# VectorE forms the rope products of the first and third attention straight from the PSUM bank

## The diff under test

In the first and third attention VectorE reads the bank itself: one product with the cosines over 128 partitions, and two products with the sines over 64 partitions each, which read one half of the bank and write the other half of `rot2`. ScalarE's three copies and GpSimd's two products are gone; GpSimd's sum stays in its slot and waits for VectorE's last product, as does the next use of the bank.

```diff
--- before.py
+++ after.py
@@ -95,8 +95,8 @@
 
 
 
-AT_FFN = dict(q_cos=-46, q_sin=-43, q_full=-42, q_hi=-41, q_rest=-40, q_mid=-39, q_lo=-38, q_save=-37,
-              k_cos=-37, k_sin=-36, k_full=-35, k_hi=-34, k_rest=-33, k_mid=-32, k_lo=-30, k_save=-29)
+AT_FFN = dict(q_full=-42, q_hi=-41, q_rest=-40, q_mid=-39, q_lo=-38, q_save=-37,
+              k_full=-35, k_hi=-34, k_rest=-33, k_mid=-32, k_lo=-30, k_save=-29)
 AT_MLA = dict(q_full=-48, q_hi=-47, q_rest=-46, q_mid=-45, q_lo=-44, q_save=-43,
               k_full=-44, k_hi=-43, k_rest=-42, k_mid=-41, k_lo=-40, k_save=-39,
               r_full=-41, r_hi=-40, r_rest=-39, r_mid=-38, r_lo=-37, r_save=-36)
@@ -361,7 +361,7 @@
                   "k_mid k_lo k_saved v_ready v_taken stack_in0 stack_in1 q_full k_full max_ready max_taken mT_ready mT_taken m_in0 "
                   "m_in1 st_ready exp_done masked pv_ready av_taken avT_ready normed norm_link hT_ready hT_taken "
                   "o_ready o_taken resid_in stored ln_link ln_root ")
-        FFN_ONLY = ("y_ready y_saved q_taken q_turned q_cos q_sin k_taken k_turned k_cos k_sin lat_ready lat_taken lat_link lat_root lat_normed "
+        FFN_ONLY = ("y_ready y_saved q_taken k_taken lat_ready lat_taken lat_link lat_root lat_normed "
                     "lT_ready lT_taken half_in halved route_link route_root n2_ready n2T_ready n2T_taken lg_ready choose_link "
                     "rank_ready rank_link scattered rows_zero")
         MLA_ONLY = "ra_ready r_cos r_sin r_full r_hi r_rest r_mid r_lo r_saved"
@@ -773,25 +773,16 @@
                             normalise(lat, raw, lmv, lrs[:, 0, :], s["lat_normed"])
 
                     if s["ffn"]:
-                        for name in "qk":
-                            if now := due(s, t, par, slot, at[name + "_cos"]):
-                                pool.wait_ge(s[name + "_turned"], now[0] + 1)
-                                pool.tensor_tensor(rot1[:, :], rot1[:, :], const("fcos"), ALU.mult).then_inc(s[name + "_cos"], 1)
-                            if now := due(s, t, par, slot, at[name + "_sin"]):
-                                pool.wait_ge(s[name + "_turned"], now[0] + 1)
-                                pool.tensor_tensor(rot2[:, :], rot2[:, :], const("fsin"), ALU.mult).then_inc(s[name + "_sin"], 1)
                         if now := due(s, t, par, slot, at["q_full"]):
                             b, _ = now
-                            pool.wait_ge(s["q_cos"], b + 1)
-                            pool.wait_ge(s["q_sin"], b + 1)
+                            pool.wait_ge(s["q_taken"], b + 1)
                             if some(b):
                                 pool.wait_ge(s["k_hi"], b)
                                 pool.wait_ge(s["k_rest"], b)
                             pool.tensor_tensor(full[:, :], rot1[:, :], rot2[:, :], ALU.add).then_inc(s["q_full"], 1)
                         if now := due(s, t, par, slot, at["k_full"]):
                             b, _ = now
-                            pool.wait_ge(s["k_cos"], b + 1)
-                            pool.wait_ge(s["k_sin"], b + 1)
+                            pool.wait_ge(s["k_taken"], b + 1)
                             pool.wait_ge(s["q_rest"], b + 1)
                             pool.tensor_tensor(full[:, :], rot1[:, :], rot2[:, :], ALU.add).then_inc(s["k_full"], 1)
                     elif now := due(s, t, par, slot, at["r_full"]):
@@ -926,17 +917,6 @@
                         act.wait_ge(s["r_hi"], b)
                         act.wait_ge(s["r_rest"], b)
                     act.activation(full[:, :], ps_mix[:, :], ACT.Copy).then_inc(s[use + "_full"], 1)
-                if use in ("q", "k") and s["ffn"]:
-                    act.wait_ge(s[use + "_ready"], b + 1)
-                    if use == "k":
-                        act.wait_ge(s["q_full"], b + 1)
-                    elif some(b):
-                        act.wait_ge(s["k_full"], b)
-                    half = P // 2
-                    act.activation(rot1[:, :], ps_mix[:, :], ACT.Copy).then_inc(s[use + "_taken"], 1)
-                    act.wait_ge(s[use + "_taken"], b + 1)
-                    act.activation(rot2[0:half, :], rot1[half:P, :], ACT.Copy)
-                    act.activation(rot2[half:P, :], rot1[0:half, :], ACT.Copy).then_inc(s[use + "_turned"], 1)
                 if use == "lat":
                     act.wait_ge(s["lat_ready"], b + 1)
                     if some(b):
@@ -1486,6 +1466,16 @@
             def mix(use, b, par):
 
                 R = slice(0, 2 * ROPE)
+                if use in ("q", "k") and s["ffn"]:
+                    half = P // 2
+                    dve.wait_ge(s[use + "_ready"], b + 1)
+                    if use == "k":
+                        dve.wait_ge(s["q_full"], b + 1)
+                    elif some(b):
+                        dve.wait_ge(s["k_full"], b)
+                    dve.tensor_tensor(rot1[:, :], ps_mix[:, :], const("fcos"), ALU.mult)
+                    dve.tensor_tensor(rot2[0:half, :], ps_mix[half:P, :], const("fsin", half), ALU.mult)
+                    dve.tensor_tensor(rot2[half:P, :], ps_mix[0:half, :], const("fsin")[half:P, :], ALU.mult).then_inc(s[use + "_taken"], 1)
                 if use == "rope":
                     dve.wait_ge(s["ra_ready"], b + 1)
                     if some(b):
```

## What the kernel has to compute

```python
x = x + 0.5 * _L0_ffn_ref(_layernorm(x), ...)   # first attention, first experts
x = x + _L0_attn_ref(_layernorm(x), ...)        # second attention
x = x + 0.5 * _L0_ffn_ref(_layernorm(x), ...)   # third attention, second experts

def apply_rope(x):                    # on q and on k in the first and third attention
    ang = pos * inv_freq
    sin, cos = jnp.sin(ang), jnp.cos(ang)
    x1, x2 = x[..., :half], x[..., half:]
    return jnp.concatenate([x1 * cos - x2 * sin, x1 * sin + x2 * cos], axis=-1)

def mla_attention(x, ...):            # 16 heads of 8
    q = x @ Wq.T
    latent = layernorm(x @ Wdkv.T)    # 64 wide
    k, v = latent @ Wuk.T, latent @ Wuv.T
    q, k = apply_rope(q), apply_rope(k)
    scores = where(causal, q k^T / sqrt(8), -inf)
    return (softmax(scores) @ v) @ Wo.T
```

## Baseline

| what | value |
|---|---|
| time, median of 3 runs | 2626.8 us (2622.66 to 2629.09) |
| profiled execution: its own time, its span | 2625.12 us, 2622.7 us |
| TensorE busy (matmul) | 2366.6 us, 90% |
| VectorE busy | 1812.2 us, 69% |
| ScalarE busy | 1730.0 us, 66% |
| GpSimd busy | 1780.1 us, 68% |
| chain that ended last | PE 62%, DVE 10%, issue 9%, ACT 6%, DMA 4%, POOL 3% |
| TensorE idle before chunks of the maxima, until VectorE took an earlier one | 70.7 us |
| TensorE idle before the scores, until ScalarE's exponentials | 42.8 us |

### Profiler output for the unedited kernel

The page is one execution under the profiler, slowest core; times in us unless marked ns, Lnnn a source line. Parts: engine busy times, 40 slices in busy tenths (PEclk is TensorE's granted clock), DMA queues, the critical chain, the costliest instruction groups (busy, mean ns, idle before and its releaser), DMA issues.

```text
span 2622.7 us, 60667 instructions
## 1 busy us (share of the span) xinstructions
PE 2366.6 (90%) x18299; PEld 1320.0 (50%) x18363; DVE 1812.2 (69%) x7946; ACT 1730.0 (66%) x2872; POOL 1780.1 (68%) x2141
## 2 busy tenths in 40 slices
PE   2899999999989889999999999988999999999898
PEld 1344444444448764544545445444444444444597
DVE  4788888888843357667777677767888888888232
ACT  2477777778756545556565655656777777777665
POOL 7679898989545654445445445556889898984465
PEclk9999999999989998999999999998999999999899
DMA  2243434333333364655646656423343443432342
GB/s 77 73 95 81 103 87 99 92 92 93 79 102 98 109 149 106 132 121 112 136 106 130 125 110 132 104 49 80 79 100 93 93 93 91 102 78 62 119 122 77
DMA packets 221731, 261.22 MB, mean 100 GB/s; under 512 B 25428, under 2 KB 193306, under 8 KB 211936
## 3 DMA queue, kind: packets, MB, share of 16 engines
q1 hardware_dynamic: 208432, 226.96, 38.3%
q0 software_dynamic: 12544, 29.47, 3.3%
q10 hardware_dynamic: 432, 0.92, 0.1%
HBM read 173.54 MB, written 84.49 MB: 98 GB/s over the span
## 4 chain that ended last, share of the span: by engine, by line
PE 62%; DVE 10%; issue 9%; ACT 6%; DMA 4%; SPq 3%; POOL 3%; DVEq 0%; POOLq 0%; ACTq 0%
PE ps_pv L1277 14%; PE ps_max L1255 13%; PE ps_scores L1237 11%; DVE masked L1534 7%; PE ps_mix L1150 5%; PE ps_mix L1156 4%; PE ps_scores L1324 4%; PE ps_scores L1334 4%; PE ps_scores L1240 3%; DMA qstack<-mT 3%; PE ps_mix L1146 3%; ACT probs L911 3%; SPq L571 1%; ACT rot L936 1%; SPq L556 1%
## 5 line engine op out<-in xcount | busy, mean ns | idle before, releaser
L1534 DVE CUSTOM_DVE_ANT_0 masked<-ps_max,con 128x512 bf16<-128x512 f32 (+3 forms) x3072 | 1395.5, 487 | 469.9 <-PE ps_max L1255 446.0
L911 ACT ACTIVATE probs<-ps_scores 128x1024 f32<-128x1024 f32 x960 | 972.0, 1019 | 406.8 <-PE ps_scores L1240 234.2
L1255 PE MATMUL ps_max<-kstack,qstack 112*128 112x512 bf16 (+3 forms) x3072 | 772.7, 307 | 76.5 <-DVE mx L1534 70.7
L702 POOL TENSOR_SCALAR_AFFINE_SELECT probs<-probs 128x512 f32<-128x512 f32 x768 | 477.9, 637 | 403.2 <-ACT probs L911 401.4
L1237 PE MATMUL ps_scores<-qstack,kstack 113*128 113x512 bf16 (+3 forms) x3072 | 673.1, 301 | 58.9 <-ACT probs L911 42.8
L1277 PE MATMUL ps_pv<-probs,vones 128*18 128x512 f32 (+3 forms) x6144 | 529.8, 440 | 11.3 <-POOL probs L702 11.3
L1255 PEld LDWEIGHTS ps_max<-kstack,qstack 112*128 112x128 bf16 x3072 | 259.8, 99 | 541.8 <-DVE mx L1534 396.9
L1237 PEld LDWEIGHTS ps_scores<-qstack,kstack 113*128 113x128 bf16 x3072 | 281.0, 98 | 208.1 <-ACT probs L911 45.3
L1534 DVE DVE_READ_ACCUMULATOR2_ANT mx<- 128x1 f32 x3072 | 253.2, 82 | 0.4
L1240 PE MATMUL ps_scores<-qrope,krope 128*128 128x384 bf16 (+3 forms) x960 | 247.7, 295 | 0.0
L1277 PEld LDWEIGHTS ps_pv<-probs,vones 128*18 128x18 f32 x6144 | 123.3, 97 | 239.9 <-issue 200.3
(11 more groups left out here) (157 smaller groups left out, 3057.5 us busy)
## 6 DMA issues: line engine op xcount, KB each, us to landing
kstack<-k_dram SPq DMA_DIRECT2D x576, 64.0 KB
tok<-sorted_dram SPq DMA_DIRECT2D x76, 257.0 KB, 2.8
q_dram<-qparts SPq DMA_DIRECT2D x48, 384.0 KB, 2.6
k_dram<-kparts SPq DMA_DIRECT2D x48, 384.0 KB, 2.6
qstack<-q_dram SPq DMA_DIRECT2D x96, 192.0 KB
qstack<-r_dram SPq DMA_DIRECT2D x64, 256.0 KB
kstack<-r_dram SPq DMA_DIRECT2D x64, 256.0 KB
qstack<-q_dram SPq DMA_DIRECT2D x96, 128.0 KB
```

Source lines behind the costliest of these rows:

```text
L702: last = pool.affine_select(out=v, in_=v, compare_op=ALU.is_ge, fill=0.0, base=0, pattern=[[0, 4], [1, P]], channel_multiplier=-1)
L911: act.activation(probs[quad % 2][:, piece, :], ps_scores[c % 2][:, :], ACT.Exp, scale=s["scale"])\
L1255: last = pe.matmul(ps[:, k * width:(k + 1) * width], qstack[par][0:s["krows"], h + k, i * P:(i + 1) * P], kstack[par][0:s["krows"], h + k, ...
L1534: last = dve.tensor_tensor_reduce(masked[n % 2][:, k * width:(k + 1) * width], ps_max[n % 2][:, k * width:(k + 1) * width], const("mask")[ ...
```

## Measured

Run time went up by 1.8%.

| what | before | after |
|---|---|---|
| time, median | 2624.84 us (2622.66 to 2629.09, 4 runs) | 2671.49 us (2668.22 to 2675.32, 4 runs) |
| ratio to before, with 95% interval | | 1.0182 (1.0164 to 1.0199) |
| span of the profiled execution | 2622.7 us | 2671.8 us |
| busy TensorE, VectorE | 2366.6, 1812.2 us | 2376.6, 1925.1 us |
| busy ScalarE, GpSimd | 1730.0, 1780.1 us | 1624.9, 1624.8 us |

The kernel became slower by 47 us, though ScalarE and GpSimd together lost 260 us of work and VectorE gained 113 us. The windows view of the kernel after in its third attention has the columns of the earlier trace rows: VectorE is now busy 476 of 560 us, 85%, where the earlier trace rows have 80%.

What follows compares the result with a forecast made beforehand. The prediction took TensorE to set the pace, in step with VectorE through the two banks of the maxima. About +1.3 us at q and +0.6 us at k, +1.9 us in 32 steps, +61 us, gave 2686 us, range 2630 to 2720 us.

Steps and rivals of the forecast that it cites:

- the loss: Whole kernel: slower by over 0.3%, chance 0.79; 2686 us predicted against 2624.84 us before.
- The turn after a q: First and third attention, at q: TensorE's turn of the maxima about 1.5 us later, 0.2 us given back, about +1.3 us.
- At a k the turn: First and third attention, at k: turn late by about as much, scores' 0.96 us wait for ScalarE gone, about +0.6 us.
- GpSimd's products lay off the path: First and third attention: GpSimd's two products of 1.27 us for each q and k, claimed to lie off the path.
- the 61 us of the forecast: Total loss over 32 steps of the first and third attention, at +1.9 us per step.

## Looking back

### Why the prediction was right on the loss, and which step of it was wrong

The main cause: TensorE sets the pace of these steps, and the change puts 2.06 us of VectorE work between the projection of q (or k) and the next use of the same PSUM bank, the turn of the maxima, which stands in TensorE's stream ahead of everything else. TensorE's wait there rose from 9.6 to 81.9 us in the whole run. ScalarE and GpSimd, which lost 260 us of work, were not what the steps waited for most. The time rose from 2624.84 to 2671.49 us, ratio 1.0182 (1.0164 to 1.0199); 2686 us had been forecast, with a range from 2630 to 2720 us.

- The turn after a q was to start about 1.5 us later, with 0.2 us given back by ScalarE's relief, +1.3 us. It starts 1.54 us later, and the next turn on that bank is 1.28 us later, as its weight load no longer waits 0.33 us for ScalarE. Right.
- At a k the turn was to be late by about as much, with the scores behind it no longer waiting 0.96 us for ScalarE, +0.6 us. The turn is 1.27 us later, the scores 0.44 us later, and the stretch from k to the next q is 0.65 us longer. The mechanism is right. That the sum comes out so close is partly luck: the turn is 0.2 us less late than assumed, and 0.21 us that the next chunk of the maxima adds behind the scores were not in the sum. With ScalarE's two half copies left out of the kernel before, the scores at k came 1.1 us earlier, but the time cannot be told from that of the kernel before (ratio 0.9984, interval 0.9964 to 1.0004): the wait for the exponentials fell by 28 us, and waits for the transfer of the maxima and for GpSimd's masks grew by 31 us. Why those waits grow was not followed further.
- The loss has two sources, which the prediction had not parted. The figures are for a steady step, with one wait taken out that the next point explains. With VectorE as before but the bank held until ScalarE's third copy, a step lost 0.99 us, all at q. With 1.87 us of other VectorE instructions put at the place of the products and the bank freed as before, it lost 0.31 us at k and 0.54 us at q, as chunks of the maxima came late. Both together, in the kernel after, lost 0.65 us at k and 1.28 us at q, 1.93 us. With the bank freed early by one copy of ScalarE, the wait for it fell back to 9.5 us, but the kernel took 2800.54 us: VectorE's cosine product, now from SBUF, took up to 2.64 us, and TensorE's wait for the maxima rose to 220.3 us. So that run does not price the held bank by itself.
- The step that was wrong: that GpSimd's products lay off the path. In the kernel before, VectorE's first comparison of the routing (the choice of experts) met a product of GpSimd, took 0.61 us instead of 0.17 us, and TensorE waited 0.49 us for the chunk of the maxima behind it. In the kernel after, the comparison took 0.17 us in all 32 steps, and in the steady ones that wait was gone. So a step lost 1.93 - 0.49 = 1.44 us, which is 46 us if all 32 were steady, and not the 61 us of the forecast; 47 us were measured. With GpSimd's two products put back into the kernel after, unused, GpSimd's sum came later and met the comparison, which took 0.78 us; the wait came back as 0.95 us, and the time rose to a ratio of 1.0274 (1.0256 to 1.0292).
- That gain is one of timing, not of less work. Dropping the same products from the kernel before gave a ratio of 0.9985 (0.9970 to 1.0001): GpSimd's sum and masking then stood beside the comparisons, and the wait rose from 0.49 to 0.84 us.

### What to carry to other kernels

When work moves between engines, cost it by who waits for the resource that it holds: a bank that all small products share is held for as long as its slowest reader takes, and work put ahead of the reductions that free TensorE's banks is paid for even on an engine that is 69% busy. Before an engine is called off the path, look for short instructions of another engine that are stretched beside it. A run that changes one thing can shift such meetings: compare stretches of a steady step with that wait taken out, not totals alone; in the runs with the bank held longer and with VectorE's stream longer, a step grew by 1.69 and 1.43 us, of which 0.99 and 0.85 us were the cost that was asked for.

### What the runs showed of the hardware

- VectorE's comparisons, with both inputs in SBUF, ended just after the GpSimd instruction that was running when they started. A comparison of 128 x 16 numbers took 0.17 us alone; it took 0.61 us beside a product of GpSimd (1992.79 to 1993.40, product to 1993.36) and 1.27 us when GpSimd's sum had started 0.02 us ahead of it (2100.78 to 2102.05, sum to 2102.02). An addition of the same size with one input in the PSUM bank took 0.17 us although it started 0.02 us after a masking of 0.63 us (at 1991.51 in the kernel before). The Trainium skill, page "SBUF — State Buffer", section "SBUF: two separate sides", says that a VectorE instruction with two SBUF inputs and a GpSimd instruction that reads SBUF block one another, whichever comes second waiting until the first has finished. The comparisons agree, with VectorE as the second.
- The rope products with one input in the PSUM bank were not held: 64 of each lasted 0.67 to 0.69 us, also inside GpSimd's masking (0.68 us at 2019.29, masking from 2019.01 to 2020.82). The Trainium skill, page "SBUF — State Buffer", section "Who interferes with whom", says that a VectorE instruction with at most one SBUF input, outside some faster modes, does not contend with GpSimd. The durations agree. The cosine product from an SBUF copy lasted up to 2.64 us.
- A VectorE product of 512 columns over 64 partitions took 0.68 to 0.69 us, as one over 128 partitions did: splitting by partitions made the sine product twice as dear.
